# Router gates from two tanh, one comparison, one weighting; the norm's shift on GpSimd

## The edit

The softmax over two logits with gap g = v1 - v0 is (1 - tanh(g/2))/2 and (1 + tanh(g/2))/2. ScalarE now computes both tanh values, where it computed exp(g); VectorE adds 1 inside the one weighting, and the factor 1/2 moves into the 0.25 of `hidden`. Both chosen experts are compared in one operation, straight with the integer indices. `nmr = -mean * rstd` moves from VectorE to GpSimd, as two products around the power, and VectorE waits, before it starts new moments, for the shift of the tile before.

```diff
-TOP = 9
+TOP = 5
...
-            def deviation(done, normed, v, r, t):
+            def deviation(done, normed, m, neg, v, r, shift, t):
                 count = pool.compute_val(t * 5 + 3)
                 pool.wait_ge(consts_ready, 1)
                 pool.wait_ge(done, count)
                 if counted(t):
                     pool.wait_ge(normed, t)
+                pool.tensor_tensor(out=neg[:, :], in0=m[:, :, 0], in1=minus_one[:, :], op=ALU.mult)
                 pool.tensor_tensor(out=r[:, :], in0=v[:, :], in1=minus_half[:, :], op=ALU.pow).then_inc(done, 1)
+                pool.wait_ge(done, t * 5 + 4)
+                pool.tensor_tensor(out=shift[:, :], in0=neg[:, :], in1=r[:, :], op=ALU.mult).then_inc(done, 1)
...
             def gap(S, t):
                 act.wait_ge(S.gap, t + 1)
-                act.activation(gv[:, 1, :], gv[:, 0, :], ACT.Exp).then_inc(S.egap, 1)
+                act.activation(th[:, :, 0], gv[:, :], ACT.Tanh, scale=-0.5)
+                act.activation(th[:, :, 1], gv[:, :], ACT.Tanh, scale=0.5).then_inc(S.egap, 1)
...
             def moments(done, src, b, m, v, t):
+                if counted(t):
+                    count = dve.compute_val(t * 5)
+                    dve.wait_ge(consts_ready, 1)
+                    dve.wait_ge(done, count)
...
-            def shift(done, normed, m, r, s, t):
-                dve.wait_ge(done, t * 5 + 4)
-                if counted(t):
-                    dve.wait_ge(normed, t)
-                dve.scalar_tensor_tensor(out=s[:, :], in0=m[:, :, 0], scalar=-1.0, in1=r[:, :],
-                                         op0=ALU.mult, op1=ALU.mult).then_inc(done, 1)
...
                 dve.wait_ge(S.top, t * TOP + 3)
-                dve.tensor_copy(ixf[:, :, :], ix8[:, :, 0:2]).then_inc(S.top, 1)
+                dve.tensor_tensor(hot[:, :, :, :], iota8[:, :].unsqueeze(1).unsqueeze(1).to_broadcast([P, SUB, 2, EXPERTS]),
+                                  ix8[:, :, 0:2].unsqueeze(3).to_broadcast([P, SUB, 2, EXPERTS]),
+                                  ALU.is_equal).then_inc(S.top, 1)
+            def gates(S, t):
+                dve.wait_ge(S.egap, t + 1)
                 dve.wait_ge(S.top, t * TOP + 4)
-                for k in range(2):
-                    ins = dve.tensor_tensor(hot[:, k], iota8[:, :, :],
-                                            ixf[:, :, k:k + 1].to_broadcast([P, SUB, EXPERTS]), ALU.is_equal)
-                ins.then_inc(S.top, 1)
-            def gates(S, t):
-                dve.wait_ge(S.egap, t + 1)
-                dve.tensor_scalar(gv[:, 2, :], gv[:, 1, :], 1.0, None, ALU.add).then_inc(S.top, 1)
-                dve.wait_ge(S.top, t * TOP + 6)
-                dve.reciprocal(gv[:, 3, :], gv[:, 2, :]).then_inc(S.top, 1)
-                dve.wait_ge(S.top, t * TOP + 7)
-                dve.tensor_tensor(gv[:, 4, :], gv[:, 1, :], gv[:, 3, :], ALU.mult).then_inc(S.top, 1)
-                dve.wait_ge(S.top, t * TOP + 8)
-                for k in range(2):
-                    ins = dve.tensor_tensor(hot[:, k], hot[:, k],
-                                            gv[:, 3 + k, :].unsqueeze(2).to_broadcast([P, SUB, EXPERTS]), ALU.mult)
-                ins.then_inc(S.top, 1)
-                dve.wait_ge(S.top, t * TOP + 9)
+                flat = hot[:, :, :, :].rearrange("p j k e -> p (j k) e")
+                dve.scalar_tensor_tensor(out=flat, in0=th[:, :, :].rearrange("p j k -> p (j k)").unsqueeze(2)
+                                         .to_broadcast([P, 2 * SUB, EXPERTS]), scalar=1.0, in1=flat,
+                                         op0=ALU.add, op1=ALU.mult).then_inc(S.top, 1)
+                dve.wait_ge(S.top, t * TOP + 5)
                 if counted(t):
                     dve.wait_ge(S.gates_T, t)
-                dve.tensor_tensor(gate[:, :, :].rearrange("p e j -> p j e"), hot[:, 0], hot[:, 1], ALU.add).then_inc(S.gates, 1)
+                dve.tensor_tensor(gate[:, :, :].rearrange("p e j -> p j e"), hot[:, :, 0, :], hot[:, :, 1, :],
+                                  ALU.add).then_inc(S.gates, 1)
...
-                dve.scalar_tensor_tensor(out=dst, in0=ub[:, o, :], scalar=0.5, in1=psB[o],
+                dve.scalar_tensor_tensor(out=dst, in0=ub[:, o, :], scalar=0.25 if c < ROUTED else 0.5, in1=psB[o],
                                          op0=ALU.mult, op1=ALU.mult).then_inc(S.h, 1)
```

More of the change, by code:

```diff
@@ L141, in macaron @@
         ident = sb("ident", [P, P])
-        iota8 = sb("iota8", [P, SUB, EXPERTS])
+        iota8 = sb("iota8", [P, EXPERTS])
         turn_t = sb("turn_t", [P, 2, SEQ])
@@ L157, in macaron @@
         var, var2 = sb("var", [P, SUB]), sb("var2", [P, SUB])
-        minus_half = sb("minus_half", [P, SUB])
+        minus_half, minus_one = sb("minus_half", [P, SUB]), sb("minus_one", [P, SUB])
+        mneg, mneg2 = sb("mneg", [P, SUB]), sb("mneg2", [P, SUB])
         rstd2, nmr2 = sb("rstd2", [P, SUB]), sb("nmr2", [P, SUB])
@@ L164, in macaron @@
         ix8 = sb("ix8", [P, SUB, EXPERTS], U32)
-        ixf = sb("ixf", [P, SUB, 2])
-        hot = sb("hot", [P, 2, SUB, EXPERTS])
-        gv = sb("gv", [P, 5, SUB])
+        hot = sb("hot", [P, SUB, 2, EXPERTS])
+        gv = sb("gv", [P, SUB])
+        th = sb("th", [P, SUB, 2])
         gate = sb("gate", [P, EXPERTS, SUB])
@@ L502, in _ @@
             pool.memset(minus_half[:, :], -0.5)
+            pool.memset(minus_one[:, :], -1.0)
             pool.memset(head_of[:, :], 1.0)
-            pool.iota(ix8[:, :, :].bitcast(I32), pattern=[[0, SUB], [1, EXPERTS]], base=0, channel_multiplier=0)
+            pool.iota(ix8[:, 0, :].bitcast(I32), pattern=[[1, EXPERTS]], base=0, channel_multiplier=0)
             link(pool.memset(pick[:, 0:32], 1.0))
@@ L511, in _ @@
                                pattern=[[-DH, 32]], channel_multiplier=1)
-            pool.tensor_copy(iota8[:, :, :], ix8[:, :, :].bitcast(I32))
+            pool.tensor_copy(iota8[:, :], ix8[:, 0, :].bitcast(I32))
             link(pool.affine_select(out=three, in_=three, compare_op=ALU.is_ge, fill=0.0, base=0,
@@ L557, in deviation @@
                     pool.wait_ge(normed, t)
+                pool.tensor_tensor(out=neg[:, :], in0=m[:, :, 0], in1=minus_one[:, :], op=ALU.mult)
                 pool.tensor_tensor(out=r[:, :], in0=v[:, :], in1=minus_half[:, :], op=ALU.pow).then_inc(done, 1)
+                pool.wait_ge(done, t * 5 + 4)
+                pool.tensor_tensor(out=shift[:, :], in0=neg[:, :], in1=r[:, :], op=ALU.mult).then_inc(done, 1)
             def front_dev(S, t):
-                deviation(S.stats, S.xn, var, rstd, t)
+                deviation(S.stats, S.xn, mv, mneg, var, rstd, nmr, t)
             def back_dev(t):
-                deviation(stats2, xn2_ready, var2, rstd2, t)
+                deviation(stats2, xn2_ready, mv2, mneg2, var2, rstd2, nmr2, t)
             pool.sem_inc(exp_done, RING)
@@ L917, in moments @@
                 dve.tensor_scalar(v[:, :], m[:, :, 1], EPS, None, ALU.add).then_inc(done, 1)
-            def shift(done, normed, m, r, s, t):
-                dve.wait_ge(done, t * 5 + 4)
-                if counted(t):
-                    dve.wait_ge(normed, t)
-                dve.scalar_tensor_tensor(out=s[:, :], in0=m[:, :, 0], scalar=-1.0, in1=r[:, :],
-                                         op0=ALU.mult, op1=ALU.mult).then_inc(done, 1)
             def front_moments(S, t):
                 moments(S.stats, tok_sub, bn, mv, var, t)
-            def front_shift(S, t):
-                shift(S.stats, S.xn, mv, rstd, nmr, t)
             def top_two(S, t):
@@ L944, in top_two @@
                 dve.wait_ge(S.top, t * TOP + 2)
-                dve.tensor_tensor(gv[:, 0, :], mx8[:, :, 1], mx8[:, :, 0], ALU.subtract).then_inc(S.gap, 1)
+                dve.tensor_tensor(gv[:, :], mx8[:, :, 1], mx8[:, :, 0], ALU.subtract).then_inc(S.gap, 1)
                 for j in range(SUB):
@@ L949, in top_two @@
                 dve.wait_ge(S.top, t * TOP + 3)
-                dve.tensor_copy(ixf[:, :, :], ix8[:, :, 0:2]).then_inc(S.top, 1)
-                dve.wait_ge(S.top, t * TOP + 4)
-                for k in range(2):
-                    ins = dve.tensor_tensor(hot[:, k], iota8[:, :, :],
-                                            ixf[:, :, k:k + 1].to_broadcast([P, SUB, EXPERTS]), ALU.is_equal)
-                ins.then_inc(S.top, 1)
+                dve.tensor_tensor(hot[:, :, :, :], iota8[:, :].unsqueeze(1).unsqueeze(1).to_broadcast([P, SUB, 2, EXPERTS]),
+                                  ix8[:, :, 0:2].unsqueeze(3).to_broadcast([P, SUB, 2, EXPERTS]),
+                                  ALU.is_equal).then_inc(S.top, 1)
@@ L966, in gates @@
-                for k in range(2):
-                    ins = dve.tensor_tensor(hot[:, k], hot[:, k],
-                                            gv[:, 3 + k, :].unsqueeze(2).to_broadcast([P, SUB, EXPERTS]), ALU.mult)
-                ins.then_inc(S.top, 1)
-                dve.wait_ge(S.top, t * TOP + 9)
```

(18 more changed lines are left out.)

## The program it belongs to

```python
def _layernorm(x, eps=1e-05):
    return (x - mean(x)) / sqrt(var(x) + eps)

def _L0_ffn_ref(x, router_w, router_b, routed_w1, routed_w3, routed_w2, shared_w1, shared_w3, shared_w2):
    xf = x.reshape(T, D)
    logits = xf @ router_w + router_b
    topk_vals, topk_idx = jax.lax.top_k(logits, 2)
    sparse = jnp.full_like(logits, -jnp.inf)
    sparse = sparse.at[jnp.arange(T)[:, None], topk_idx].set(topk_vals)
    gates = jax.nn.softmax(sparse, axis=-1)
    # _expert: (silu(xf @ w1) * (xf @ w3)) @ w2, hidden width 64
    routed = vmap(_expert)(xf, routed_w1, routed_w3, routed_w2)      # 8 experts
    shared = vmap(_expert)(xf, shared_w1, shared_w3, shared_w2).sum(axis=0)  # 2 experts
    return einsum('etd,te->td', routed, gates) + shared

x = x + 0.5 * _L0_ffn_ref(_layernorm(x), ...)
x = x + _L0_attn_ref(_layernorm(x), w_qkv, w_o, log_scale)     # 16 heads of width 8, rotated, causal
x = x + 0.5 * _L0_ffn_ref(_layernorm(x), ...)
```

## Baseline

| | |
|---|---|
| median of 3 runs (lowest, highest) | 647.77 us (646.72, 650.13) |
| profiled execution: time, span | 646.78 us, 645.0 us |
| PE busy | 544.8 us (84%) |
| VectorE (DVE) busy | 437.9 us (68%) |
| ScalarE (ACT) busy | 402.7 us (62%) |
| GpSimd (POOL) busy | 287.6 us (45%) |
| VectorE, 80 to 160 us / 180 to 515 / 560 to 620 | 73.44 / 182.98 / 50.23 us |
| VectorE, mean of one at L950, L960, L962, L964, L967 | 536, 571, 178, 439, 250 ns |
| VectorE, router of one tile of the first stage | L945 starts at 101.57 us, L973 ends at 108.92 us |
| GpSimd's power (L558), mean of one | 1055 ns |
| GpSimd's products at L579, in the last stage | 564.87 to 567.39, 569.17 to 570.46, 575.36 to 576.63 us |
| granted TensorE clock, whole span | 0.96 |

### Profiler output for the unedited kernel

The page is one execution under the profiler, slowest core; times in us unless marked ns, Lnnn a source line. Parts: engine busy times, 40 slices in busy tenths (PEclk is TensorE's granted clock), DMA queues, the critical chain, the costliest instruction groups (busy, mean ns, idle before and its releaser), DMA issues. The chain is left out here.

```text
span 645.0 us, 13098 instructions
## 1 busy us (share of the span) xinstructions
PE 544.8 (84%) x3890; PEld 333.1 (52%) x3890; DVE 437.9 (68%) x933; ACT 402.7 (62%) x602; POOL 287.6 (45%) x403
## 2 busy tenths in 40 slices
PE   3567786976977489999999999999999598788886
PEld 2456665865866333333333333333334477666776
DVE  5849999889887505555555555555556989888874
ACT  3327254335413389999999999999997333332231
POOL 6135567647637233333333333333334345445533
PEclk9978999988989669999999999999999989999999
DMA  8931456455465933333333333333322344342323
GB/s 222 266 74 42 100 177 186 112 180 170 128 195 174 366 116 107 114 114 114 114 114 114 114 114 114 114 114 114 115 51 50 99 116 124 100 108 89 74 74 84
DMA packets 50676, 81.64 MB, mean 127 GB/s; under 512 B 7505, under 2 KB 22225, under 8 KB 50641
## 3 DMA queue, kind: packets, MB, share of 16 engines
q1 hardware_dynamic: 48912, 78.09, 41.5%
q10 hardware_dynamic: 1728, 3.15, 1.5%
HBM read 49.50 MB, written 31.72 MB: 126 GB/s over the span
## 5 line engine op out<-in xcount | busy, mean ns | idle before, releaser
L864 ACT ACTIVATE pr<-ps 128x1024 f32<-128x1024 f32 x288 | 264.3, 1532 | 3.2 <-PE ps L1453 3.2
L691 POOL TENSOR_SCALAR_AFFINE_SELECT pr<-pr 128x256 f32<-128x256 f32 (+1 forms) x224 | 98.4, 456 | 160.3 <-ACT pr L864 156.3
L1472 PE MATMUL ps<-pr,vv 128*32 128x512 f32 (+3 forms) x1536 | 154.5, 498 | 1.1 <-POOL pr L691 1.1
L1453 PE MATMUL ps<-qst,kst 32*128 32x512 f32 (+2 forms) x768 | 131.2, 428 | 4.5 <-issue 2.4
L1453 PEld LDWEIGHTS ps<-qst,kst 32*128 32x128 f32 x768 | 64.2, 186 | 121.8 <-ACT pr L864 99.8
L762 ACT ACTIVATE tu<-ps 128x512 f32<-128x512 f32 x80 | 47.5, 594 | 105.8 <-PE ps L1280 104.4
L579 POOL TENSOR_TENSOR pr<-pr 128x512 f32<-128x512 f32 x64 | 81.7, 1287 | 45.0 <-DMA pr<-g_d 23.4
L1327 PE MATMUL ps<-w,pr 128*128 128x128 f32 x640 | 85.2, 282 | 19.5 <-POOL pr L579 19.3
L1198 DVE RECIPROCAL half<-half 128x1024 f32<-128x1024 f32 x15 | 98.3, 6553 | 0.5
L1327 PEld LDWEIGHTS ps<-w,pr 128*128 128x128 f32 x640 | 81.9, 197 | 26.3 <-POOL pr L579 16.6
L979 DVE SCALAR_TENSOR_TENSOR tu<-tu,ps 128x512 f32<-128x512 f32 x80 | 54.3, 679 | 28.5 <-ACT tu L762 28.3
(11 more groups left out here) (133 smaller groups left out, 696.5 us busy)
## 6 DMA issues: line engine op xcount, KB each, us to landing
pr<-g_d SPq DMA_DIRECT2D x32, 512.0 KB, 6.5
v_d<-vst SPq DMA_DIRECT2D x32, 256.0 KB, 2.3
qst<-qs_d SPq DMA_DIRECT2D x16, 512.0 KB, 3.5
kst<-ks_d SPq DMA_DIRECT2D x16, 512.0 KB, 4.3
vv<-v_d SPq DMA_DIRECT2D x16, 512.0 KB, 3.3
qs_d<-rh SPq DMA_DIRECT2D x16, 256.0 KB, 2.9
ks_d<-rh SPq DMA_DIRECT2D x16, 256.0 KB, 3.0
qs_d<-mrow SPq DMA_DIRECT2D x4, 512.0 KB, 6.2
```

The costliest lines, as they stand in the source:

```text
L691: ins = pool.affine_select(out=blocks, in_=blocks, compare_op=ALU.is_ge, fill=0.0, base=0, pattern=[[0, blocks.shape[1]], [1, P]], channel ...
L864: act.activation(pr[:, k % PROBS, :], psS[k % RING], ACT.Exp, scale=SCALE).then_inc(exp_done, 1)
L1453: ins = pe.matmul(psS[k % RING][:, h * TILE + at:h * TILE + at + n], kst[rows, p, kb * P:(kb + 1) * P], qst[rows, p, q:q + n], start=True, ...
L1472: ins = pe.matmul(psO[32 * g:32 * g + 32, h, q - h * TILE:q - h * TILE + w], vv[:, p, kb, g, :], pr[:, (2 * c + g // 2) % PROBS, x:x + w], ...
```

## A guess before measuring

VectorE was taken to set the time outside attention. Seven steps of each feed-forward stage save 14 + 19 = 33 us, less about 5 for first and last steps: 28 us, so 620 us, range 606 to 636.

## Measured

Change in run time: -3.6%.

| | before | after |
|---|---|---|
| median | 648.95 us | 626.08 us |
| lowest, highest (4 runs each) | 646.72, 650.53 | 623.39, 628.29 |
| ratio after/before, 95% interval | | 0.9641 [0.9601, 0.9680] |
| profiled execution: time, span | 646.78, 645.0 us | 627.28, 625.6 us |
| DVE / ACT / POOL / PE busy | 437.9 / 402.7 / 287.6 / 544.8 | 405.7 / 404.7 / 296.0 / 541.3 |

The kernel became 3.6% faster, 22.9 us by the medians. The two profiled spans differ by 19.4 us. The first attention scores start at 225.62 us before and 215.72 us after, 9.9 us earlier; from there to the first residual of the last stage it is 301.1 and 300.7 us; from that residual to the last one 114.8 and 105.7 us, 9.1 us less. So in these two executions the two feed-forward stages share the gain in halves, and attention has no part in it.

A forecast was written before the change was run, and what follows sets the result against it.

The forecast's parts named there:

- The durations in the rows are mostly waiting: VectorE's router and shift operations: the profiled 56 us mostly wait for GpSimd products to end, so less comes back.
- 2.0 us saved per step of the last stage: Last feed-forward stage: comparisons 1.1, gates 0.6, shift 0.7, together 2.4 of 18.0 us, cut to 2.0 for TensorE's 14.9.
- 2.7 us saved per step of the first stage: First feed-forward stage: router, running 101.57 to 108.92 us, ends 2.7 to 3.9 us earlier; 2.7 taken, seven steps, 19 us.
- About 5 us less for the first and last steps: Both feed-forward stages: about 5 us deducted from 33 because the first and last steps' ends hang on a gate transfer.
- 0.7 us a step of the last stage from the shift on GpSimd: Last stage: 1.1 us saved at the shift, 0.4 paid for two more small GpSimd operations and a semaphore.
- The way to the other side: Chain to the normalised tile: each added GpSimd operation costs the power's 1.02 us, giving 655 us; chance of slower 0.04.

## Looking back

### Why the prediction was right, and where it missed

The main cause: VectorE's operations, with the norm on ScalarE and the products on TensorE that hang on them, set the step of both feed-forward stages, and the router's small operations among them (those that pick a token's two experts and form their gates) were long because each waited for a GpSimd operation to end. With the router's operations alone changed and the shift left on VectorE, the time fell from 649.9 to 629.6 us (ratio 0.9688), nearly all of what the whole change gave (0.9641); from the logits' bias to the gates the router of a tile then took 5.1 to 5.4 us in steps three to six of the first stage, for 6.9 to 8.0 before. In a step of the last stage VectorE's work fell from 15.4 to 13.0 us and the step from 18.0 to 15.8. What is not separated is how much of this was waiting and how much the removed operations' own length: with GpSimd idle the add, the reciprocal and the product of the gates take 0.16 to 0.18 us each.

- *The durations in the rows are mostly waiting, and the fewer operations will wait for the same GpSimd ends.* Right. With GpSimd's operations cut to half their length the single wait of the same VectorE instructions was about 0.7 us instead of 1.2 to 1.3. VectorE's busy time fell by 32 us, where the mean durations of the removed operations in the kernel before add up to 56; the final addition of the gates rose from 216 to 882 ns without a change to it. The Trainium skill, "SBUF — State Buffer", section "Who interferes with whom", says that a VectorE instruction with two inputs in SBUF contends with a GpSimd instruction that reads SBUF, and that with one in a two-port mode whichever issues first has the shared pair of ports for its whole length while the other is fully blocked. The traces agree: operations of 4 to 64 columns with two SBUF inputs wait to the end of the GpSimd one, the gates' add with its one input takes 0.16 us beside an idle GpSimd and 1.26 beside a busy one, and the reciprocal, with one input as well, takes 178 ns at any time.
- *2.0 us saved per step of the last stage.* Right in size: 2.1, 2.8, 1.6, 2.1 and 2.6 us in the five steady ones, on average 2.2. But the reason for the limit was put wrongly, so the size is partly luck: not TensorE's 14.9 us, but a loop over the transfer of the gates to DRAM and back, 15.8 us long on average. The kernel with the router part alone runs in it already. With the broadcast made to wait for no gates, the steps of the changed kernel fell to 15.1 us on average, those of the kernel before stayed at 18.0.
- *2.7 us saved per step of the first stage, in seven steps, 19 us.* This is the term that was mis-sized. The stage gave 9.9 us (13.1 in a second pair of traces), not 19. The sum took one step's router, 101.57 to 108.92 us, for all seven. In the kernel before, the router took 4.0 us in the first two steps, where it met gaps in GpSimd's row (the add 0.16 us at 85.06), 8.0 us in the third and 6.9 to 7.1 in the next three, and the last interval has none. After the change it took 3.9 and 5.5 us in the first two, 5.3 in the next three and 4.6 in the sixth. So the first two steps had nothing of the kind to give, the third gave 2.8 us at the router and the next three 1.7, 1.8 and 2.4. By whole steps, the first three saved 1.7, minus 0.6 and 1.7 us, the next three 3.4, 3.5 and 4.9, part of which is TensorE's clock (below), and the last lost 3.9. In that last one a 2.8 us wait for a transfer at GpSimd's first product left TensorE idle for 3.3 us (before there was none), after which its products ran at the lower clock; the stretch shows 0.82 against 1.00. This long last interval came in both traces of the change's first stage (19.2 and 19.1 us) and in neither part alone (16.2 with the router part, 15.7 with the shift); why the two together make it is open. Also the step from which the forecast started is not one of 22.5 us: from one residual to the next it is 23.8, with VectorE busy for 21.6. The forecast of 28 us compares with 19.4 in the profiled executions and 22.9 by the medians.
- *About 5 us less for the first and last steps.* Too little: the last interval of each stage grew, 3.9 and 2.8 us, and the one before it saved only 0.7 us in the last stage. The allowance was for both stages together, and was smaller than these two losses.
- *The clock of TensorE.* Not in the sum. In the kernel before TensorE stood 3.2 to 3.9 us in four steps of the first stage until the gates came, and the next products ran at 1.2 GHz for about 3 us (a product of 512 columns took 0.63 us instead of 0.39; 0.93 on average over the step). After the change that wait is 0.9 us; three steps show 1.00 at 18.3 to 20.4 us, two at 0.92 took 21.2 and 21.9. The lower clock came there behind the same wait of 0.9 us, so what decides is open. Filling the wait in the kernel before with products that nothing uses lifted the clock to 1.00 and cut three steps from 23.6 to 23.8 us to 22.4 to 23.0. So an estimated 0.6 to 1.5 us of the 3.4 saved in such a step is clock, from these runs and from the two kinds of steps after the change (21.9 and 20.4 us); it is rough, as a second execution of the same first stage before the change had these three steps at 24.2 to 25.6 us with the clock at 0.86 to 0.87. The Trainium skill, "TensorE: Matmul & The Clock Gate", section "HAM oscillation — how this bites in real kernels", says that idle gaps of TensorE drop its clock; the trace of before agrees, with 3.2 us of waiting ahead of products at half speed.
- *0.7 us a step of the last stage from the shift on GpSimd.* Not shown as a term of its own. The two small products cost 0.24 and 0.20 us as assumed, and ScalarE's idle time before the norm fell from 29.6 to 8.7 us. Yet the shift moved alone made the kernel slower, 655.2 us (ratio 1.0073 [1.0046, 1.0099]): the five steady steps of the last stage gained 0.4 to 2.2 us each, three of the first lost 1.2 to 2.2 and one 4.2, as the router's waits came to lie along an unbroken row of GpSimd operations: it took 7.8 us instead of 4.0 in the one that lost 4.2, and 8.3 instead of 7.0 in others, with the granted clock at 0.81 to 0.93. (The losses of 1.2 to 2.2 us are near what this stage varies by from execution to execution; the loss of 4.2 and the router's lengths are not.) On top of the router part it brought 3.5 us by the medians, within the intervals (0.9641 [0.9601, 0.9680] against 0.9688 [0.9651, 0.9726]), so what it adds there is open; by the steps it gained in the last stage (16.6 to 15.8 us on average) and not in the first.
- *The way to the other side, each added GpSimd operation at the power's 1.02 us.* It did not come: they took a fifth of that. The slowdown of the shift alone came by another way, which the prediction did not have.

### What to carry to other kernels

Price a small VectorE operation by what GpSimd runs beside it, not by its mean: each one of them that needs the shared ports costs up to one GpSimd operation, so what counts is how many waits there are and whether GpSimd's row has gaps; look at every step of the pipeline for this, since one step's router was twice as long as another's here (8.0 and 4.0 us). When a step gets shorter, look first for the latency loop that had slack, here a round trip to DRAM behind work that TensorE does before it, and price a stage's drain by itself. And where TensorE waits in every step for a small result, count what the products behind the wait cost at the clock that follows, too.

### What the runs showed that was not expected

- Cutting GpSimd's 512-column operations in two left the time unchanged (1.0001): the single wait fell from 1.2 or 1.3 to about 0.7 us, but more operations met one, and two halves take 1.42 us for 1.27.
- On GpSimd a product of 128 x 4 took 0.20 to 0.24 us, the power of the same shape 1.01 us.
- Two parts that each touch the same queue need not add: minus 20.3 us and plus 5.4 us alone, minus 22.9 us together.
- The gates' broadcast back from DRAM (two transfers of 512 KB) took 6.7 us in some turns of the loop and 9.6 in another (from 559.10 us); the first products behind them started 17.2 and 15.4 us apart.
